# Expert weights turned by DMA instead of TensorE: GpSimd writes reordered float16 halves, four banks for applied rows, one block fewer ahead of the experts

### Which function is being tuned?

```python
def _L0_ffn_ref(hidden_states, gW1, gb1, gW2, gb2, eW1, eb1, eW2, eb2):
    x = jnp.transpose(hidden_states, (1, 0, 2))
    h = jax.nn.relu(jnp.einsum('bsh,oh->bso', x, gW1) + gb1)
    gate = jnp.einsum('bsh,eh->bse', h, gW2) + gb2
    g = gate.mean(axis=1)
    W1 = jnp.einsum('be,eoi->boi', g, eW1)
    b1 = g @ eb1
    W2 = jnp.einsum('be,eoi->boi', g, eW2)
    b2 = g @ eb2
    y = jax.nn.relu(jnp.einsum('bsi,boi->bso', x, W1) + b1[:, None, :])
    y = jnp.einsum('bsi,boi->bso', y, W2) + b2[:, None, :]
    return jnp.transpose(y, (1, 0, 2))
...
x = x + _L0_ffn_ref(_layernorm(x, axis=-1), ...)
```

### Which lines change?

- GpSimd now does one step per stage, `cut_weights`: eight reordering casts from `wnat` straight to float16 (`hi`), then eight subtractions `wnat` - `hi` to float16 (`lo`), each 128 x 128.
- SP turns `hi` and `lo` by one DMA transpose each (128 x 1024 float16) into `room.whi` and `room.wlo`, where the columns stood. For stage st it first waits until all mixes of stage st-2 are done, and behind the two transposes it issues the load of stage st+2.
- `turn_weights` on TensorE, `keep_rows` on ScalarE, and `wcol`, `wrow`, `psW` are gone. `mix` waits for both transposes of its stage at v = 0.
- Stages 0 and 1 are loaded, cut and turned in the state-space block. Stage 0 is cut between the two powers of the normalisation. SP waits for these transposes before the block ends.
- The gates' block is merged into the loop's block; its product goes to bank 7.
- `apply_bank` rotates over banks 4 to 7, and its waits are shifted by one.

```diff
+        wnat1 = zs[:, 0, 0:E * P].rearrange("p (e n) -> p e n", e=E)
...
+        wcut = [[h2[2 * n + m][:, :].bitcast(F16) for m in range(2)] for n in range(2)]
...
+            load_weights(sp, a, wnat0, room, 0)
             sp.wait_ge(gate_in, 16 * 7)
+            sp.wait_ge(y_ready, NG * TB)
+            load_weights(sp, a, wnat1, room, 1)
+            for st in range(2):
+                sp.wait_ge(ln.turned, 4 + 2 * st)
+                turn_weights(sp, room, wcut[st], st)
+            for st in range(2):
+                sp.wait_ge(room.whi_in[st], 16)
+                sp.wait_ge(room.wlo_in[st], 16)
...
             ln.pair_power(pool, slice(0, EARLY), 1)
+            pool.wait_ge(clipped, NG * (T + 1))
+            pool.wait_ge(room.wnat_in[0], 16)
+            cut_weights(pool, room, wnat0, wcut[0], 0)
             ln.pair_power(pool, slice(EARLY, NPAIR), 2)
-            pool.wait_ge(room.wnat_in, 16)
-            pool.wait_ge(ln.turned, 4)
-            first_columns(pool, wnat0, room.wcol[0], room.col_made)
+            pool.wait_ge(room.wnat_in[1], 16)
+            cut_weights(pool, room, wnat1, wcut[1], 1)
...
+def cut_weights(pool, room, wnat, cut, st):
+
     nat = wnat.rearrange("p e (v q h a) -> p v h q e a", v=4, q=4, h=2)
+    hi, lo = (c.rearrange("p (v h q e a) -> p v h q e a", v=4, h=2, q=4, e=E) for c in cut)
+    for v in range(4):
+        for h in range(2):
+            pool.tensor_copy(hi[:, v, h], nat[:, v, h]).then_inc(room.hi_cut, 1)
+    pool.wait_ge(room.hi_cut, 8 * st + 8)
+    for v in range(4):
+        for h in range(2):
+            pool.tensor_tensor(lo[:, v, h], nat[:, v, h], hi[:, v, h], ALU.subtract).then_inc(room.lo_cut, 1)
+
+
+def turn_weights(sp, room, cut, st):
+    sp.wait_ge(room.hi_cut, 8 * st + 8)
+    sp.dma_start_transpose(room.whi[st % 2], cut[0]).then_inc(room.whi_in[st % 2], 16)
+    sp.wait_ge(room.lo_cut, 8 * st + 8)
+    sp.dma_start_transpose(room.wlo[st % 2], cut[1]).then_inc(room.wlo_in[st % 2], 16)
...
+        def cut(pool, st):
+            pool.wait_ge(room.wnat_in[st % 2], 16 * (st // 2 + 1))
+            if st >= 4:
+                pool.wait_ge(room.whi_in[st % 2], 16 * (st // 2))
+                pool.wait_ge(room.wlo_in[st % 2], 16 * (st // 2))
+            cut_weights(pool, room, wnat[st % 2], wcut[st % 2], st)
...
         def apply_bank(n):
-            return bank(psum, 5 + n % 3)
+            return bank(psum, 4 + n % 4)
+
+        psG = bank(psum, 7, T)
...
+            for st in range(2, 4):
+                load_weights(sp, a, wnat[st % 2], room, st)
...
             for st in range(2, NST):
-                sp.wait_ge(col_made, 8 * (st - 1))
-                load_natural(sp, st)
+                for m in mixed:
+                    sp.wait_ge(m, 4 * (st - 1))
+                turn_weights(sp, room, wcut[st % 2], st)
+                if st + 2 < NST:
+                    load_weights(sp, a, wnat[st % 2], room, st + 2)
...
             def mix(st, v):
                 n = 4 * st + v
-                pe.wait_ge(lo_cut, 2 * st + v // 2 + 1)
+                if v == 0:
+                    pe.wait_ge(room.whi_in[st % 2], 16 * (st // 2 + 1))
+                    pe.wait_ge(room.wlo_in[st % 2], 16 * (st // 2 + 1))
...
-                if r == 0 and G == 3:
-                    pe.wait_ge(h_kept, 4 * ob + 1)
-                elif r == 0 and ob:
-                    pe.wait_ge(added, 8 * (ob - 1) + 5 + G + 1)
+                if r == 0 and ob:
+                    pe.wait_ge(added, 8 * (ob - 1) + 4 + G + 1)
...
-                        if v % 2 == 0 and st + 1 < NST:
-                            turn_weights(pe, st + 1, v // 2)
...
-                        if v % 2 == 0 and st + 1 < NST:
-                            keep_rows(act, st + 1, v // 2)
```

### Where does the old version spend its time?

The page is one execution under the profiler, slowest core; times in us unless marked ns, Lnnn a source line. Parts: engine busy times, 40 slices in busy tenths (PEclk is TensorE's granted clock), DMA queues, the critical chain, the costliest instruction groups (busy, mean ns, idle before and its releaser), DMA issues. The chain is left out here.

```text
span 2605.3 us, 59585 instructions
## 1 busy us (share of the span) xinstructions
PE 2463.5 (95%) x23988; PEld 1541.3 (59%) x23988; DVE 1761.7 (68%) x3205; ACT 1201.7 (46%) x2037; POOL 1798.6 (69%) x1483
## 2 busy tenths in 40 slices
PE   5999999999999999999999999999987788899998
PEld 3666666666666666666666666666544122366665
DVE  5766666666666666666666666666666899766665
ACT  3343343344434334443434344343346788556665
POOL 5877777877777777777777777777511688565553
PEclk8999999999999999999999999999999899999999
DMA  7899989989999898999999999999840000021221
GB/s 207 178 183 184 185 180 174 194 173 187 179 187 179 177 193 171 187 179 185 182 188 183 177 189 178 183 183 188 172 99 1 21 1 1 14 74 55 60 59 43
DMA packets 1061619, 373.42 MB, mean 143 GB/s; under 512 B 983936, under 2 KB 1031680, under 8 KB 1061216
## 3 DMA queue, kind: packets, MB, share of 16 engines
q1 hardware_dynamic: 1061344, 369.61, 70.1%
HBM read 122.02 MB, written 4.19 MB: 48 GB/s over the span
## 5 line engine op out<-in xcount | busy, mean ns | idle before, releaser
L570 PE MATMUL psum<-yN,hT 128*128 128x384 f16 (+1 forms) x3328 | 838.2, 327 | 10.4 <-DMA lT<-xT 6.5
L571 PE MATMUL psum<-yN,lT 128*128 128x192 f16 (+1 forms) x3328 | 815.9, 246 | 0.0
L553 PE MATMUL psum<-yT,Q 128*128 128x512 f16 (+2 forms) x4096 | 744.8, 334 | 0.0
L553 PEld LDWEIGHTS psum<-yT,Q 128*128 128x128 f16 x4096 | 377.2, 97 | 374.3 <-issue 87.7
L509 POOL TENSOR_TENSOR pl<-prob,ph 128x1601 f16<-128x1601 f32 x128 | 414.3, 3237 | 222.5 <-DVE ph L852 222.5
L843 DVE TENSOR_REDUCE mx<-psum 128x1 f32<-128x801 f32 (+1 forms) x512 | 500.5, 988 | 88.9 <-PE psum L553 83.7
L509 POOL TENSOR_TENSOR xT<-xT 128x1601 f16<-128x1601 f32 x128 | 413.5, 3231 | 175.4 <-DVE xT L852 130.0
L570 PEld LDWEIGHTS psum<-yN,hT 128*128 128x128 f16 (+1 forms) x3328 | 325.7, 98 | 219.4 <-issue 13.6
L730 ACT ACTIVATE xT<-psum,nb 128x1601 f32<-128x1601 f32 x128 | 204.4, 1597 | 509.8 <-DVE nb L845 505.6
L730 ACT ACTIVATE prob<-psum,nb 128x1601 f32<-128x1601 f32 x128 | 204.4, 1597 | 508.6 <-DVE nb L845 504.4
L571 PEld LDWEIGHTS psum<-yN,lT 128*128 128x128 f16 (+1 forms) x3328 | 326.3, 98 | 6.2
(11 more groups left out here) (195 smaller groups left out, 3348.3 us busy)
## 6 DMA issues: line engine op xcount, KB each, us to landing
stage<-in_ctxN SPq DMA_DIRECT2D x96, 384.0 KB
wnat<-in_WF SPq DMA_DIRECT2D x31, 512.0 KB, 4.2
stage<-in_ctxT SPq DMA_DIRECT2D x32, 400.5 KB
stage<-in_ctxT SPq DMA_DIRECT2D x64, 200.2 KB
stage<-in_ctxT SPq DMA_DIRECT2D x32, 400.0 KB
stage<-in_ctxT SPq DMA_DIRECT2D x64, 200.0 KB
OT<-Oh SPq DMA_TRANSPOSE x256, 2.8
Q<-in_WkS SPq DMA_DIRECT2D x8, 256.0 KB, 7.6
```

The costliest lines, as they stand in the source:

```text
L553: ins = pe.matmul(psS[:, lo:hi], Q[p % 2][:, q, b, tt * P:(tt + 1) * P], yT[b][:, y, lo:hi], start=False, stop=(n == 3))
L570: pe.matmul(psO[:, 0:2 * CTX], hT[G % 2][0:k, n, :], yN[b][0:k, n, :], start=(n == 0), stop=False)
L571: ins = pe.matmul(psO[:, 0:CTX], lT[G % 2][0:k, n, :], yN[b][0:k, n, 0:CTX], start=False, stop=(n == JN - 1))
```

### How fast was the old version?

| what | value |
|---|---|
| time, median of 3 runs | 2604.76 us (2600.94 to 2606.59) |
| span of the profiled execution | 2605.3 us |
| its TensorE, VectorE, ScalarE, GpSimd busy | 2463.5, 1761.7, 1201.7, 1798.6 us |
| gates' block begins | 2274.4 us |
| first mix / last DVE eviction of a mix begins | 2280.6 / 2588.1 us |

### What did the forecast say?

The prediction took TensorE's work to bound even steps, with the mix and eviction cycle close under it as second bound. Loop 17.2 plus experts' start 3.1 gave 20.3 us, so 2604.8 - 20.3 = 2584.5 us, range 2578 to 2596.

### Did it help?

New time over old: 0.9941, so faster.

| what | before | after |
|---|---|---|
| time, median (lowest to highest) | 2603.78 us (2600.94 to 2606.59) | 2588.52 us (2587.25 to 2591.05) |
| span of the profiled execution | 2605.3 us | 2587.7 us |
| eleven early rows (L126) begin | 2251.92 us | 2251.78 us |
| from these rows to the experts' block | 22.47 us | 24.52 us |
| from the block's start to the first DVE eviction | 7.78 us | 4.49 us |

Four runs of each kernel give a ratio of 0.9941, with a 95% interval of 0.9928 to 0.9954: the change takes 0.6% away. The forecast was 20.3 us less, the medians differ by 15.3 (12.0 to 18.7 by the interval) and the spans by 17.6. The sign and the main mechanism were right. The size was too large: 20.3 lies above the interval.

The account below looks back on a forecast made before the run.

Parts of the forecast that it names:

- The loop: Expert stages: 62 weight turns (37 us) leave TensorE, of which 7.8 + 9.0 + 0.4 = 17.2 us were to come back.
- half 15: Last half of the expert stages, without a weight turn in steps 4 and 6; forecast to gain 0.42 us at step 2.
- half 0: First half of the expert stages, without applied work; gain counted as nothing, at most 2.4 us.
- the eviction ring: Mix, eviction and mix through two pairs of banks; claimed as second bound, close under TensorE's own work.
- the floor of an even step: Shortest even step the mix and eviction cycle allows, claimed 2.00 us; behind an odd step 2.24.
- Even halves: Numbers 2 to 14: steps 2, 4, 6 gain 0.31 us each, step 0 0.19, step 7 stays; 1.12 x 7 = 7.8 us.
- Odd halves: Numbers 1 to 13: step 2 gains 0.42 us, steps 4 and 6 0.43 each; 1.28 times 7 = 9.0 us.
- The start of the experts: First mix waits only for `Gbd` (2.3 us), whose first product shortens without GpSimd's subtraction beside it (0.8): 3.1 us gained.
- the cut of stage 0: State-space block: GpSimd's 6.0 us of cutting fits its 7.43 us idle ahead of the second power, so hidden.
- The ring with a floor of 2.24 behind each step: Rival: with applied work and DVE's add, no step falls below 2.24 us; time 2592.8 us, chance 0.15.
- Late transposes: Rival: DMA transposes sometimes land late, 0.3 us a stage, 9 us lost; about 2594 us, chance 0.10.
- GpSimd as the bound: Rival: subtractions of 1.0 us make a stage 10.4 us; 2626 us, chance 0.06 including serial DMA transposes.

### Why was the prediction right, and where it was off?

**The loop: right in kind, 1.5 us too large.** 17.2 forecast, 15.7 found (305.97 - 290.24). Added up by halves: the even ones gave 6.7 for 7.8, the odd ones 8.0 for 9.0, half 15 0.4 as forecast, half 0 0.7 for nothing. The experiments bear out its main point, that less than half of the 37 us that leave TensorE comes back: with the turns back the loop is as it was, and with shorter evictions the even halves fall to 15.12, so there the eviction ring takes over. In the odd halves it does so at step 2 only; steps 4 and 6 are TensorE's before and after.

- *Pairs of steps.* I took 2.00 as the floor of an even step and 2.24 for an odd one. They came out at 1.93 and 2.30, the same sum of 4.24. So what an even step gained below 2.00 the odd one gave back. The profiles with turns show how far this goes: behind an even step of 1.97 the odd one is 2.27, and behind one of 2.10 or more it stays at 2.19 or 2.20 (steps 1 and 5; step 3 stays at 2.39). Up to there the floor belongs to two steps and not to one. Before, the odd step was 2.24 behind an even one of any length (2.00, 2.31, 2.42, 2.85), so that the sum is the same before and after may be chance.
- *Even halves.* 17.62 for 17.4; the gain is 18.53 - 17.62 = 0.91, not 1.12. Of the 0.21 that is missing, 0.09 is step 3 (2.39), the two additional waits, which I had left out of the sum altogether. The rest is the last pair: behind a step 6 of 1.93, step 7 grew from 2.69 to 2.89, where I had written "stays".
- *Odd halves.* 18.52 for 18.5, the gain 1.24 for 1.28. Steps 4 and 6 at 2.42, as forecast from half 15. That row was the right one to take: it carries TensorE's own work.
- *Irregular stalls.* Halves 1, 5, 7 and 13 were longer than 18.52 by 0.1 to 0.8 us. TensorE's rows mark those of halves 1 and 5 as "issue", nothing that the profile shows; those of half 13 they do not mark. In the middle of a mix, half 1, step 3:

```profile
2305.83 0.60 PE L1779 MATMUL psum<-Gbd,Q 32*128 32x256 f16 x11
2307.01 0.28 PE L1779 MATMUL psum<-Gbd,Q 32*128 32x256 f16 x1 [0.58 <-issue]
```

  They come back at some places in many variants (step 3 of half 13 lasted 2.69 to 2.71 in five kernels, but 2.39 in three, and 2.30 to 2.55 in the three with the waits early), and before had one as well (step 2 of half 1, 3.37). Their cause is open. They cost from 0.2 to 2.2 us in a profile, as much as most of the single edits here gain.
- *Half 0.* 19.29 for 19.97. I counted nothing there, within a bound of 2.4.

**The start of the experts: right, and given back in part.** The 3.1 us were forecast from the first mix waiting only for `Gbd` (2.3) and from `Gbd` itself (0.8). The stretch from the block's start to the first mix fell by 3.3. The first product takes 0.42 for 1.26: the step rested on one pair of rows and a rule of the Trainium skill, and the added subtraction bears it out.

**The step that failed** is "In the state-space block the cut of stage 0 (6.0) goes into GpSimd's 7.43 idle ... Hidden". For GpSimd it was: 5.9 us of cut, 1.92 of idle left ahead of the power. But I asked only whether GpSimd had the time. Beside the cut DVE's eleven rows took 0.4 longer, that 0.4 lengthened TensorE's idle time from 1.40 to 1.78, and with it the clock fell and cost 1.65. Together 2.05 us, so that of the 3.3 only 1.2 stay. With the loop's 15.7, and 0.6 of the tail and of the part ahead of these rows, which is scatter, this makes the 17.6 of the spans.

**Sizes.** Subtraction 0.436 for 0.45, cast 0.300 as its bound, stage 5.2 for 6.0 (short instructions overlap: eight casts took 1.95, not 2.40). Transposes landed in 3.5 and 4.1 us for 3.7 (medians); loads took 5.1 for 4.2, as they now stand behind the transposes. Spare time 4.9 for 3.8.

**The rivals.** The ring with a floor of 2.24 behind each step would have shown even steps of 2.24; they are 1.93. Late transposes would have shown as waits for `Q<-whi` or `Q<-wlo`; there are none until SP is held back by two mixes. GpSimd as the bound would have left it no idle time; it waits 112.3 us. Neither were the transposes serial at the rate that the Trainium skill gives for one block (VectorE: DVE Perf Modes, "The three transpose paths", 1309 ns): eight blocks landed in 3.5 to 4.1 us, so here that figure was no rate per block.

### What carries over to other kernels?

When work is taken off the busiest engine, look for the next ring through the same buffers, and take its floor over a whole turn of the ring: here two steps of 4.24 us held while the even one stayed under about 2.05, and only 16 of 37 us came back. Ask it of each kind of step: the ring capped the gain in even halves, while steps 4 and 6 of odd ones stayed TensorE's own. Idle time on an engine is cover for that engine alone: before moving work into it, ask which engine beside it reads the same memory just then, and whether the delay lengthens a gap in front of TensorE. And put waits that are long met outside the path between the wait that binds and the work that it holds.

### What did the runs show of the hardware?

- TensorE's granted clock was 0.50 (1.2 of 2.4 GHz) behind an idle time of 1.78 to 1.80 us in seven of nine profiles, and 1.00 in all five with 1.40 or less; eight matmuls of 512 float32 columns took 5.3 us for 3.67 at the lower level. Some 18 us later, after TensorE had been idle 2.3 to 2.8 us ahead of the gates' product, the clock fell in all thirteen profiles of changed kernels: from the start of the product where it had been kept up (1.11 to 1.12 us, five of six profiles), in its course or up to 2 us behind it in the others (0.66 to 0.76). At the first mix it was 0.50 in all fourteen profiles, before included.
- Two semaphore waits that had been met for microseconds cost TensorE 0.20 us where the eviction ring did not bind (step 3 of half 0, 2.39 to 2.19), and 0.09 where it took the rest (2.39 to 2.30).
- Eight blocks of 128 x 128 float16 by one DMA transpose landed in 3.5 us, and in 4.1 as the second of two (medians of 30); issuing one took SP 1.23 to 1.9 us, once 2.5. With as many bytes transposed as loaded the DMA share rose from 0.22 to 0.65, so a byte transposed took about twice the DMA time of a byte loaded.
- DVE was slowed beside GpSimd in two degrees: a float16 product with two inputs took 1.15 us for 0.42 beside a GpSimd subtraction, and eleven float32 scalings with one tensor input, beside GpSimd's casts and subtractions, took 4.03 for 3.65.
